# Attention and FP4 feed-forward on one core: the last group's maxima-free steps with paired scores, four banks and whole value blocks

## The chip, the cores and the metric

One Trainium2 chip; the kernel runs on one core of it. The metric is device time in microseconds (us) of one execution, lower is better. The engines are named as the profile names them: PE (TensorE, the matrix engine), PEld (its weight loads), DVE (VectorE), ACT (ScalarE), POOL (GpSimd), SP (SyncE, which here issues every DMA).

## The reference

```
x: (4, 1024, 128) float32;  16 heads of size 8
xn  = layernorm(x)
qkv = xn @ W_qkv.T + b_qkv
att = softmax(q @ k.T / sqrt(8)) @ v          per batch and head, 1024 x 1024 scores
out = x + att @ W_out.T + b_out + ffn(xn)
ffn: fp4_linear(silu(fp4_linear(xn, w_gate)) * fp4_linear(xn, w_up), w_down)
fp4_linear quantizes both operands in blocks of 16 to eight magnitudes, then multiplies
```

## The kernel before

A first stage (about 140 us) normalises x, projects queries, keys and values, and runs the gate and up projections of the feed-forward part. The rest is attention. It goes over 16 **groups**: group G is batch G // 4 and four of its heads. A group has 16 **steps** s: step s takes half s // 8 of the 1024 queries (512 of them) and block s % 8 of the keys (128 of them), for four heads. A step, on the engines:

- PE computes four transposed score tiles (`scores`, L1022), bf16, 51 rows deep: 48 rows of split query and key parts and three rows that subtract the row maximum. Each fills one PSUM bank, 128 x 512. Two of the heads have their operands on SBUF partitions from 0 (parity 0), two on partitions from 64 (parity 1). `ORDER = (1, 3, 0, 2)` takes the two heads of parity 1 first and then the two of parity 0.
- ACT takes the exponential of each tile into `probs` (L871), four slots of a step each.
- PE multiplies `probs` by the value block (`weigh`, L1057), fp32, four heads side by side in four column strips of 32; the denominators come out of the same matmul. A step's `weigh` is done one step later, in two parts of 256 queries each, and accumulates over eight steps in `obank`. After steps 7 and 15 ACT copies `obank` out (`evacuate`, L889).
- PE also computes the scores once more untransposed (`row_scores`, L993) for the row maxima, 12 steps (`LEAD`) ahead, and DVE reduces them (L683). In the last group these maxima are done after step 3, as there is no next group.
- Steps 4 to 7 carry one piece of the last feed-forward product each (`ffn_job`): a transposition (L1037) or a product with the down weights (L1040), which ACT copies out (L880, L882).

A step of PE is written as two halves: maxima, scores, maxima, scores, then `weigh` of one part of the step before. At steps 1 and 9 (`s % BT == 1`) both parts of `weigh` stand in the second half, since ACT must copy `obank` out first. Score tiles and ffn pieces take the three banks `bank[0..2]` by turns; `ring_wait` holds PE until the tile that had the bank has been read by ACT.

The output projection is woven into the last group. `project(c, tiles)` (L1085) multiplies 128-token tiles of the attention output by W_out, four tiles to a chunk c, eight chunks. `PROJ_STEPS = (7, 8, 10, 11, 12, 13, 15)` gives one whole chunk to each of seven steps, two tiles in each half of the step; chunk 7 comes after the loop. Chunks 6 and 7 belong to the last batch, and their last four heads come by a second matmul (L1089) straight from the last group's `o_e`, which DVE has divided by denominators (`normalise_last`, L739 and L741) that PE has spread over the partitions (`spread_denominators`, L1067). The first 12 or 16 heads of a batch come back from DRAM by DMA (`load_batch`, L321 and L323, into `late`), and DVE multiplies them by the reciprocal denominators (`normalise`, L731). DVE adds the residual to each projected chunk (`add_residual`, L748) into one of two buffers, and SP stores it (L328).

In the last group SP issues in this order: the sums of the group before, batch 0, its denominators, the row maxima of half 1, batches 1 and 2, the reciprocal denominators of group 14 (L314); then batch 3 when those have landed, and the eight results.

Of the kernel before, what the change touches and what calls it, by code (L numbers as in the profile page):

```python
# [9 lines left out]
ACT = mybir.ActivationFunctionType  # L10
# [33 lines left out]

STEPS = 2 * BT
LEAD = 12
PROJ_STEPS = (7, 8, 10, 11, 12, 13, 15)
PSLOTS = 4
STACK_DMAS = 4
HB = CT * FF // BLOCK  # L50
# [20 lines left out]
def build(nc, x, wqkv, bqk_in, bv_in, wout, bout, wgate, wup, wdown, out):  # L71
# [10 lines left out]
    with ExitStack() as ctx:  # L82
# [45 lines left out]
        spread = sb("spread", [P, P], F32)  # L128
        att = carve("h_all", 2, 512)
        arec = carve("h_all", 2, 512)  # L130
        res = carve("h_all", 2, CT * P)
        WN = 6 * P + FF
        w_nat = carve("probs", 1, WN)[:, 0, :]
        w_a, w_b = (carve("probs", 1, WN)[:, 0, :] for i in range(2))
# [3 lines left out]
        amax = sb("amax", [P, 4, CW // BLOCK], F32)  # L138
        amax_h = sb("amax_h", [P, 4, CT * FF // BLOCK], F32)

        h_a = late[:, 0, 0:2, :].rearrange("p b t -> p (b t)")[:, 0:CT * FF]
        h_b = late[:, 0, 2:4, :].rearrange("p b t -> p (b t)")[:, 0:CT * FF]
        xn = carve("late", 2, CW)
        xq = carve("late", 2, CW)
        xnT = carve("late", 2, CW)
# [54 lines left out]
        out_ready, out_done = sem("out_ready"), [sem(f"out_done{half}") for half in range(2)]  # L200

        def blocks(ap):
            return ap.rearrange("p (n k) -> p n k", k=BLOCK)
# [33 lines left out]
        def _(sp):  # L237
# [85 lines left out]
                sp.dma_start(rdenT[0:heads * HS, b, :], rd.unsqueeze(1).to_broadcast([heads, HS, T])).then_inc(oT_in[b], 16)  # L323

            def store_result(c):
                half = c % 2
                sp.wait_ge(out_ready, c + 1)
                sp.dma_start(out_t[:, c * CT:(c + 1) * CT, :],  # L328
                             res[:, half, :].rearrange("p (n c) -> p n c", n=CT)).then_inc(out_done[half], 16)

            def group(G, par, first, last):
                if not last:
                    wait(sp, score_psum, G * ENTRIES)
                    load_stacks(G + 1, 1 - par)
                if not first:
                    store_sums(G - 1, 1)
                if last:
                    sp.wait_ge(rden_out, (GROUPS - GB) * 16)
                    sp.wait_ge(hq_ready, CHUNKS)
                    load_batch(0)  # L340
                    load_dens(G - 1, 1 - par)
                max_rows(G, 1, par)
                if last:
                    for b in range(1, B - 1):
                        load_batch(b)
                elif not first:
                    load_dens(G - 1, 1 - par)
                if not last:
                    store_sums(G, 0)
                if not first:  # L350
                    store_rdens(G - 1, 1 - par)
                if not last:
                    max_rows(G + 1, 0, 1 - par)
# [16 lines left out]
            load_batch(B - 1, GB - 1)  # L370
            for c in range(CHUNKS):
                store_result(c)
            for half in range(2):
                sp.wait_ge(out_done[half], 16 * B)


        @block.gpsimd
# [110 lines left out]
        def _(dve):  # L488
# [255 lines left out]
            def add_residual(c):  # L744
                dve.wait_ge(proj_psum, (c + 1) * CT)
                dve.wait_ge(res_ready, 2 * (c + 1))
                wait(dve, out_done[c % 2], c // 2 * 16)
                nc.vector.tensor_tensor(res[:, c % 2, :].rearrange("p (n c) -> p n c", n=CT),  # L748
                                        mxbank[c % 2][:, 0:512].rearrange("p (n c) -> p n c", n=CT),
                                        x_all[:, c * CT:(c + 1) * CT, :], ALU.add).then_inc(out_ready, 1)  # L750

            for b in range(B - 1):
                normalise(b, P)
            for c in range(CHUNKS - 2):
                if c == 2:
                    for n in range(2):
                        normalise_last(0, n)
                if c == CHUNKS - 4:
                    normalise(B - 1, (GB - 1) * HG * HS)
                add_residual(c)  # L760
            add_residual(CHUNKS - 2)
# [6 lines left out]
        def _(act):  # L768
# [95 lines left out]
            def exps(G, s):  # L864

                for j in range(HG):
                    e = entry(s, j)
                    act.wait_ge(score_psum, G * ENTRIES + (e + 1))
                    if j == 0:
                        wait(act, pv_done, G * STEPS + s - PSLOTS + 1)  # L870
                    nc.scalar.activation(probs[:, slot(G, s), ORDER[j], :], bank[e % 3][:, :], ACT.Exp,  # L871
                                         scale=SCALE).then_inc(probs_ready, 1)

            def ffn_job(G, par, s):


                e, n = entry(s, HG), s - FIRST_JOB
                act.wait_ge(score_psum, G * ENTRIES + (e + 1))
                if n % 2 == 0:
                    nc.scalar.activation(hqT, bank[e % 3][:, 0:3 * P], ACT.Copy).then_inc(probs_ready, 1)  # L880
                else:
                    nc.scalar.activation(ffn[:, 2 * par + n // 2, :], bank[e % 3][:, 0:P],  # L882
                                         ACT.Copy).then_inc(probs_ready, 1)

            def evacuate(G, half):
# [23 lines left out]
        def _(pe):  # L909
# [99 lines left out]
            def ring_wait(G, e):  # L1009

                wait(pe, probs_ready, G * ENTRIES + (e - (1, 1, 4)[e] if e < 3 else e - 2))

            def scores(G, par, s, js):

                half, st = s // BT, s % BT
                for j in js:
                    e = entry(s, j)
                    ring_wait(G, e)  # L1020
                    p, i = ORDER[j] % 2, ORDER[j] // 2
                    nc.tensor.matmul(bank[e % 3][:, :],  # L1022
                                     kst[64 * p:64 * p + SROWS, par, st // CT, i, st % CT * P:(st % CT + 1) * P],
                                     qst[64 * p:64 * p + SROWS, par, half, i, :],
                                     start=True, stop=True).then_inc(score_psum, 1)

            def ffn_job(G, par, s, chunks):


                e, n = entry(s, HG), s - FIRST_JOB  # L1030
                dst = bank[e % 3]
# [12 lines left out]
            def weigh(G, par, s, part):  # L1044
# [10 lines left out]
                cols = slice(part * 256, (part + 1) * 256)  # L1055
# [4 lines left out]
                if part == 1:  # L1060
                    m.then_inc(pv_done, 1)

            def spread_denominators(half):
# [6 lines left out]
            def project(c, tiles=range(CT)):  # L1070
# [11 lines left out]
                for k in tiles:  # L1082
# [6 lines left out]
                        m = nc.tensor.matmul(dst, att[:, half, k * P:(k + 1) * P], wout_last[:, :], start=False, stop=True)  # L1089
                    m.then_inc(proj_psum, 1)  # L1090

            def group(G, par, first, last, chunks):
                for s in range(STEPS):
                    if last and s == BT + 2:
                        spread_denominators(0)
                    if s % BT == 0:
                        pe.wait_ge(qrow_in, (G * 2 + s // BT + 1) * 32)

                    for part in range(2):
                        for k in (2 * part, 2 * part + 1):  # L1100
                            maxima_step(G, par, s, last, (k,))
                            scores(G, par, s, (k,))
                        if last and s in PROJ_STEPS:
                            project(PROJ_STEPS.index(s), (2 * part, 2 * part + 1))
                        if s % BT == 1:

                            for piece in range(2 * part):
# [5 lines left out]
                    if FIRST_JOB <= s < FIRST_JOB + JOBS:  # L1113
                        ffn_job(G, par, s, chunks)
                if last:
                    for part in range(2):
                        weigh(G, par, STEPS - 1, part)

            pe.wait_ge(stacks_in, 16 * STACK_DMAS)
            for k in range(LEAD):  # L1120
# [13 lines left out]
def slot(G, s):  # L1134

    return s % PSLOTS
# [34 lines left out]
```

## Time and profile before

| | us |
|---|---|
| median of three runs | 809.69 (808.08 to 809.86) |
| the profiled execution, its own time | 809.05 |
| its span, first to last instruction | 807.3 |
| last group, step 5 begins (PE) | 757.03 |
| last group, last copy of `obank` begins (ACT) | 795.84 |

The profile's times are counted from the start of the span. Busy time of a matmul record covers its whole way through the array, so records overlap and sums of them are more than the time that they take; the distance from one start to the next, and the pieces of the chain that ended last, are what they cost.

### The profile page before, as it was taken

The numbers are of one execution on the slowest core, as the hardware profiler recorded it, in microseconds if no ns is written. First come the engines' busy times: TensorE is split into PE (matmuls) and PEld (weight loads), VectorE is DVE, ScalarE is ACT, GpSimd is POOL, SyncE is SP. The second block draws the span as 40 slices with busy tenths as digits, with TensorE's granted clock in tenths as the row PEclk, the third lists the DMA queues.
The fourth block names the chain that finished last, engine by engine and source line by source line (L and its number), as shares of the span: only waits on it lengthen the run. The fifth ranks groups of instructions, "written<-read, shape, count | busy, mean of one in ns | idle before, by whom it ended". The sixth has DMA issues, their size and how long they took to land.

```text
span 807.3 us, 17008 instructions
## 1 busy us (share of the span) xinstructions
PE 744.5 (92%) x6815; PEld 244.2 (30%) x6815; DVE 739.8 (92%) x862; ACT 650.6 (81%) x1254; POOL 170.5 (21%) x227
## 2 busy tenths in 40 slices
PE   2688868999999999999999999999999999999996
PEld 1355531222222222222222222222222223232343
DVE  7898989999999999999999999999999999999453
ACT  2576730799999999999899989998999899989862
POOL 4200014021512151215121512151215121510100
PEclk9699985799999999999999999999999999999997
DMA  5145430202020202020202020202020202020451
GB/s 150 46 137 192 162 129 6 38 15 56 18 56 17 55 18 57 17 56 17 56 17 56 18 55 18 56 17 57 17 57 19 55 19 54 28 46 17 122 144 53
DMA packets 53039, 44.87 MB, mean 56 GB/s; under 512 B 20048, under 2 KB 41824, under 8 KB 52960
## 3 DMA queue, kind: packets, MB, share of 16 engines
q1 hardware_dynamic: 52960, 43.78, 22.1%
q8 instruction: 54, 0.88, 0.4%
q14 instruction: 25, 0.20, 0.1%
HBM read 20.14 MB, written 23.58 MB: 54 GB/s over the span
## 4 chain that ended last, share of the span: by engine, by line
DVE 57%; PE 36%; SPq 2%; issue 2%; DMA 2%; ACT 1%; ACTq 0%
DVE mx L683 47%; PE obank L1057 13%; PE mxbank L993 12%; PE bank L1022 3%; PE bank L1040 3%; DVE amax_h L608 2%; SPq L277 2%; PE mxbank L1085 1%; DMA stacks_dram<-qk_p 1%; PE bank L1037 1%; PE mxbank L959 1%; PE mxbank L961 1%; DVE stats L492 1%; DVE amax_h L617 1%; DVE late L581 1%
## 5 line engine op out<-in xcount | busy, mean ns | idle before, releaser
L871 ACT ACTIVATE probs<-bank 128x512 f32<-128x512 f32 x1024 | 552.3, 599 | 70.0 <-PE bank L1022 57.1
L683 DVE TENSOR_REDUCE mx<-mxbank 128x1 f32<-128x1024 f32 x512 | 591.0, 1211 | 16.4 <-PE mxbank L993 16.4
L993 PE MATMUL mxbank<-kst,qst 48*128 48x512 bf16 x1024 | 319.1, 393 | 21.1 <-DVE mx L683 18.2
L1057 PE MATMUL obank<-probs,v_g 128*32 128x256 f32 x4096 | 321.0, 391 | 0.0
L1022 PE MATMUL bank<-qst,kst 51*128 51x512 bf16 x1024 | 317.1, 384 | 0.7 <-ACT probs L871 0.7
L1057 PEld LDWEIGHTS obank<-probs,v_g 128*32 128x32 f32 x4096 | 84.2, 108 | 195.9 <-issue 117.3
L993 PEld LDWEIGHTS mxbank<-kst,qst 48*128 48x128 bf16 x1024 | 57.2, 94 | 235.0 <-DVE mx L683 178.0
L1022 PEld LDWEIGHTS bank<-qst,kst 51*128 51x128 bf16 x1024 | 60.2, 94 | 27.0 <-ACT probs L871 25.4
L451 POOL TENSOR_TENSOR mrow<-mxT,zero 128x32 bf16<-128x32 f32 x32 | 8.1, 252 | 245.3 <-DVE mxT L691 245.3
L221 POOL TENSOR_TENSOR late<-h_all,amax_h 128x1408 f32<-128x1408 f32 x8 | 20.7, 2588 | 143.6 <-DVE amax_h L622 143.6
L415 POOL TENSOR_TENSOR late<-late 128x1408 f32<-128x1408 f32 x8 | 25.4, 3170 | 60.0 <-DVE late L228 60.0
L443 POOL COPY v_g<-v_all 128x288 f32<-128x288 f32 x16 | 7.3, 453 | 111.4 <-PE obank L1057 111.4
L959 PE MATMUL mxbank<-wguT,late 128*128 128x352 f32 x64 | 26.4, 495 | 4.5 <-ACT late L828 3.0
L1040 PE MATMUL bank<-wdT,wguT 128*128 128x128 f32 (+1 forms) x192 | 29.9, 292 | 0.0
L834 ACT ACTIVATE probs<-mxbank 128x352 f32<-128x352 f32 x32 | 14.1, 460 | 19.4 <-PE mxbank L961 19.4
L1040 PEld LDWEIGHTS bank<-wdT,wguT 128*128 128x128 f32 (+1 forms) x192 | 23.8, 190 | 13.2 <-ACT probs L871 13.2
L417 POOL TENSOR_TENSOR late<-late 128x1408 f32<-128x1408 f32 x8 | 25.4, 3174 | 0.6
L961 PE MATMUL mxbank<-wguT,late 128*128 128x352 f32 x64 | 25.0, 472 | 0.0
L596 DVE TENSOR_TENSOR h_all<-probs,mxbank 128x352 f32<-128x352 f32 x32 | 15.9, 516 | 9.8 <-ACT probs L834 9.8
L882 ACT ACTIVATE ffn<-bank 128x128 f32<-128x128 f32 x32 | 8.9, 278 | 18.6 <-PE bank L1040 18.6
L889 ACT ACTIVATE o_e<-obank 128x512 f32<-128x512 f32 x32 | 19.3, 603 | 2.1 <-PE obank L1057 2.1
L221 POOL TENSOR_TENSOR hq<-late,amax_h 128x1408 f32<-128x1408 f32 x8 | 20.7, 2589 | 0.1
(106 smaller groups left out, 439.7 us busy)
## 6 DMA issues: line engine op xcount, KB each, us to landing
stacks_dram<-qk_p SPq DMA_DIRECT2D x96, 128.0 KB
o_dram<-o_e SPq DMA_DIRECT2D x30, 256.0 KB, 2.1
qst<-stacks_dram SPq DMA_DIRECT2D x32, 192.0 KB, 3.9
kst<-stacks_dram SPq DMA_DIRECT2D x32, 192.0 KB, 4.6
x_all<-in_x SPq DMA_DIRECT2D x4, 512.0 KB, 5.4
out_y<-h_all SPq DMA_DIRECT2D x8, 256.0 KB, 3.4
rowmax_dram<-mrow SPq DMA_DIRECT2D x96, 8.0 KB
late<-o_dram SPq DMA_DIRECT2D x3, 512.0 KB, 4.9
```

Of the source, the lines that this page charges most:

```text
L221: return engine.tensor_tensor(blocks(dst), blocks(src), scale.unsqueeze(2).to_broadcast([P, n, BLOCK]), ALU.mult)
L415: nc.gpsimd.tensor_tensor(h_a, h_a, h_b, ALU.add).then_inc(h_step, 1)
L417: nc.gpsimd.tensor_tensor(h_a, h_a, h_b, ALU.subtract).then_inc(h_step, 1)
L683: nc.vector.tensor_reduce(mx[:, half, col:col + 1], mxbank[n % 2][:, :], AX_X, ALU.max).then_inc(max_read, 1)
L871: nc.scalar.activation(probs[:, slot(G, s), ORDER[j], :], bank[e % 3][:, :], ACT.Exp, scale=SCALE).then_inc(probs_ready, 1)
L889: nc.scalar.activation(o_e[:, half, :], obank[:, :], ACT.Copy).then_inc(o_evac, 1)
L959: nc.tensor.matmul(mxbank[k % 2][:, 0:FF], xqT[:, c % 2, k * P:(k + 1) * P], wguT[:, 0, 0:FF], start=True, stop=True)
L961: nc.tensor.matmul(mxbank[k % 2][:, 512:512 + FF], xqT[:, c % 2, k * P:(k + 1) * P], wguT[:, 1, 0:FF], start=True, stop=True).then_inc(gat ...
L993: m = nc.tensor.matmul(mxbank[n % 2][:, s * 512:(s + 1) * 512], qst[64 * p:64 * p + KROWS, par, half, i, t * P:(t + 1) * P], kst[64 * p:64 ...
L1022: nc.tensor.matmul(bank[e % 3][:, :], kst[64 * p:64 * p + SROWS, par, st // CT, i, st % CT * P:(st % CT + 1) * P], qst[64 * p:64 * p + SRO ...
L1040: m = nc.tensor.matmul(dst[:, 0:P], hqT[0:rows, j * P:(j + 1) * P], wdT[0:rows, j, :], start=(j == 0), stop=(j == 2))
L1057: m = nc.tensor.matmul(obank[32 * k:32 * k + 32, cols], v_g[:, par, st, k, :], probs[:, slot(G, s), k, cols], start=(st == 0 and part == 0 ...
```

## The change

The steps 5 to 15 of the last group (`LATE = 5`) get an order of their own.

- Their scores are taken in the order heads 1, 0, 3, 2 (`LATE_ORDER`), so that neighbours are of different parity.
- Their tiles go by turns over four banks: the three from before and the upper half of `mxbank[1]`, in which maxima are no longer computed. The waits of `ring_wait` follow that.
- `weigh` is done whole, 512 queries a matmul, between the first two and the last two scores of a step. In step 9 all four scores and the projection come first.
- The projection goes in units of two tiles (`UNITS`): one in each of the steps 5 to 7, two in steps 8 and 9, one in each of the steps 10 to 15, and the last unit of chunk 6 after the last `weigh`.
- The two scratch areas of the feed-forward rounding move within `late`, so that batches 0 and 1 can be loaded early: batch 0 in group 7, batch 1 in group 11, batch 2 at the start of the last group. DVE multiplies batch 2 after it has added the residual of chunk 1; its `normalise_last(0)` moves from ahead of chunk 2 to ahead of chunk 4.
- The results have eight buffers in place of two, with one semaphore.

```diff
+LATE = STEPS - LEAD + 1
+LATE_ORDER = (1, 0, 3, 2)
+UNITS = {5: 1, 6: 1, 7: 1, 8: 2, 9: 2, 10: 1, 11: 1, 12: 1, 13: 1, 14: 1, 15: 1}
-        res = carve("h_all", 2, CT * P)
+        res = carve("h_all", CHUNKS, CT * P)
-        h_a = late[:, 0, 0:2, :].rearrange("p b t -> p (b t)")[:, 0:CT * FF]
-        h_b = late[:, 0, 2:4, :].rearrange("p b t -> p (b t)")[:, 0:CT * FF]
+        h_a = late[:, 0, 2:4, :].rearrange("p b t -> p (b t)")[:, 0:CT * FF]
+        h_b = late[:, 1, 2:4, :].rearrange("p b t -> p (b t)")[:, 0:CT * FF]
+        def ring(G, e):
+            at = e - entry(LATE, 0)
+            if G < GROUPS - 1 or at < 0:
+                return bank[e % 3]
+            if at % 4 == 3:
+                return mxbank[1][:, 512:1024]
+            return bank[(entry(LATE, 0) + at % 4) % 3]
...
-                    load_batch(0)
+                    load_batch(B - 2)
                     load_dens(G - 1, 1 - par)
                 max_rows(G, 1, par)
-                if last:
-                    for b in range(1, B - 1):
-                        load_batch(b)
-                elif not first:
+                if not first and not last:
                     load_dens(G - 1, 1 - par)
+                if G % GB == GB - 1 and GB < G < GROUPS - 1:
+                    b = G // GB - 1
+                    sp.wait_ge(rden_out, (b + 1) * (GB * 16))
+                    load_batch(b)
...
-            for b in range(B - 1):
+            for b in range(B - 2):
                 normalise(b, P)
             for c in range(CHUNKS - 2):
                 if c == 2:
+                    normalise(B - 2, P)
+                if c == CHUNKS - 4:
                     for n in range(2):
                         normalise_last(0, n)
-                if c == CHUNKS - 4:
                     normalise(B - 1, (GB - 1) * HG * HS)
...
+                at = e - entry(LATE, 0)
+                if G == GROUPS - 1 and at == 3:
+                    pe.wait_ge(max_read, GROUPS * 32)
+                elif G == GROUPS - 1 and at > 3:
+                    pe.wait_ge(probs_ready, G * ENTRIES + e - 3)
...
+            def project_units(s):
+                done = sum(UNITS[t] for t in UNITS if t < s)
+                for u in range(done, done + UNITS[s]):
+                    project(u // 2, (u % 2 * 2, u % 2 * 2 + 1))
+
+            def late_step(G, par, s):
+                if s == BT + 2:
+                    spread_denominators(0)
+                scores(G, par, s, (0, 1))
+                if s % BT == 1:
+                    scores(G, par, s, (2, 3))
+                    project_units(s)
+                    weigh(G, par, s - 1, 0, whole=True)
+                else:
+                    weigh(G, par, s - 1, 0, whole=True)
+                    scores(G, par, s, (2, 3))
+                    project_units(s)
...
                 if last:
-                    for part in range(2):
-                        weigh(G, par, STEPS - 1, part)
+                    weigh(G, par, STEPS - 1, 0, whole=True)
+                    project(CHUNKS - 2, (2, 3))
```

## Rows read from the trace of the kernel before

**Rows 1.** Two lines of the page: the engines, and the exponentials

```profile
PE 744.5 (92%) x6815; PEld 244.2 (30%) x6815; DVE 739.8 (92%) x862; ACT 650.6 (81%) x1254; POOL 170.5 (21%) x227
...
L871 ACT ACTIVATE probs<-bank 128x512 f32<-128x512 f32 x1024 | 552.3, 599 | 70.0 <-PE bank L1022 57.1
```

**Rows 2.** Busy us by stretch, then PEclk, DMA share and GB/s

```profile
740.00:745.00 5.00, 4.96 (x58) 1.22 (x51) 5.00 (x6) 4.82 (x10) 0.00 (x0) 1.00 0.03 5
...
780.00:785.00 5.00, 5.00 (x43) 2.37 (x42) 2.58 (x4) 3.20 (x6) 0.00 (x0) 1.00 0.40 112
```

**Rows 3.** Chain that ended last, steps with maxima: start, us, what

```profile
748.99 1.00 PE obank L1057 x16
749.99 0.32 PE mxbank L993
...
750.31 0.21 PE mxbank L993
...
750.52 0.57 PE obank L1057 x8
```

**Rows 4.** Timeline of PE, one pair of two parities: start, us

```profile
750.15 0.38 PE L993 MATMUL mxbank<-kst,qst 48*128 48x512 bf16 x1
750.15 0.38 PE L1022 MATMUL bank<-qst,kst 51*128 51x512 bf16 x1
```

**Rows 5.** Chain that ended last, steps without maxima and tail

```profile
756.62 0.48 PE bank L1037 x3
...
759.30 0.86 PE bank L1040 x6
...
771.86 0.05 issue
...
773.30 1.05 PE mxbank L1067 x2
774.35 0.54 PE bank L1022 x2
774.89 0.64 PE mxbank L1085 x4
775.53 0.57 PE obank L1057 x8
...
791.06 0.42 PE mxbank L1085 x2
791.48 0.22 PE mxbank L1089 x2
...
802.90 0.43 PE mxbank L1085 x2
```

**Rows 6.** Timeline of PE and ACT, step 5 to the last evacuation

```profile
757.03 0.60 PE L1022 MATMUL bank<-qst,kst 51*128 51x512 bf16 x2
...
776.03 0.60 PE L1022 MATMUL bank<-qst,kst 51*128 51x512 bf16 x2
776.45 1.09 ACT L871 ACTIVATE probs<-bank 128x512 f32<-128x512 f32 x2 [0.66 <-PE bank L1022]
...
795.84 0.60 ACT L889 ACTIVATE o_e<-obank 128x512 f32<-128x512 f32 x1 [1.68 <-PE obank L1057]
796.58 1.10 PE L1067 MATMUL mxbank<-o_e,spread 128*128 128x512 f32 x2 [0.81 <-ACT o_e L889]
```

**Rows 7.** Timeline of DVE and of SP's queue, last group

```profile
755.96 1.31 DVE L731 TENSOR_TENSOR late<-late 128x512 f32<-128x512 f32 x2
...
772.93 0.82 SPq L321 DMA_DIRECT2D late<-o_dram  x1
...
775.01 1.75 DVE L739 RECIPROCAL h_all<-mxbank 128x256 f32<-128x256 f32 x1
```

**Rows 8.** Windows of the first stage and the tail, columns as in Rows 2

```profile
50.00:55.00 5.00, 3.97 (x23) 2.78 (x22) 4.90 (x10) 4.61 (x11) 0.00 (x0) 1.00 0.53 168
...
130.00:135.00 5.00, 4.43 (x9) 0.61 (x10) 4.97 (x7) 0.00 (x0) 0.05 (x1) 0.50 0.00 0
```

More of the change, by code:

```diff
@@ L199, in build, with order @@
         last_step, last_ready = sem("last_step"), sem("last_ready")
-        out_ready, out_done = sem("out_ready"), [sem(f"out_done{half}") for half in range(2)]
+        out_ready, out_done = sem("out_ready"), sem("out_done")
+        def ring(G, e):
[5 more added lines that the diff above has]
+            return bank[(entry(LATE, 0) + at % 4) % 3]
+        def order(G, s):
+            return LATE_ORDER if G == GROUPS - 1 and s >= LATE else ORDER
         def blocks(ap):
@@ L325, in store_result @@
             def store_result(c):
-                half = c % 2
                 sp.wait_ge(out_ready, c + 1)
                 sp.dma_start(out_t[:, c * CT:(c + 1) * CT, :],
-                             res[:, half, :].rearrange("p (n c) -> p n c", n=CT)).then_inc(out_done[half], 16)
+                             res[:, c, :].rearrange("p (n c) -> p n c", n=CT)).then_inc(out_done, 16)
             def group(G, par, first, last):
@@ L372, in _ @@
                 store_result(c)
-            for half in range(2):
-                sp.wait_ge(out_done[half], 16 * B)
+            sp.wait_ge(out_done, 16 * CHUNKS)
         @block.gpsimd
@@ L746, in add_residual @@
                 dve.wait_ge(res_ready, 2 * (c + 1))
-                wait(dve, out_done[c % 2], c // 2 * 16)
-                nc.vector.tensor_tensor(res[:, c % 2, :].rearrange("p (n c) -> p n c", n=CT),
+                nc.vector.tensor_tensor(res[:, c, :].rearrange("p (n c) -> p n c", n=CT),
                                         mxbank[c % 2][:, 0:512].rearrange("p (n c) -> p n c", n=CT),
                                         x_all[:, c * CT:(c + 1) * CT, :], ALU.add).then_inc(out_ready, 1)
-            for b in range(B - 1):
+            for b in range(B - 2):
                 normalise(b, P)
@@ L870, in exps @@
                         wait(act, pv_done, G * STEPS + s - PSLOTS + 1)
-                    nc.scalar.activation(probs[:, slot(G, s), ORDER[j], :], bank[e % 3][:, :], ACT.Exp,
+                    nc.scalar.activation(probs[:, slot(G, s), order(G, s)[j], :], ring(G, e)[:, :], ACT.Exp,
                                          scale=SCALE).then_inc(probs_ready, 1)
@@ L879, in ffn_job @@
                 if n % 2 == 0:
-                    nc.scalar.activation(hqT, bank[e % 3][:, 0:3 * P], ACT.Copy).then_inc(probs_ready, 1)
+                    nc.scalar.activation(hqT, ring(G, e)[:, 0:3 * P], ACT.Copy).then_inc(probs_ready, 1)
                 else:
-                    nc.scalar.activation(ffn[:, 2 * par + n // 2, :], bank[e % 3][:, 0:P],
+                    nc.scalar.activation(ffn[:, 2 * par + n // 2, :], ring(G, e)[:, 0:P],
                                          ACT.Copy).then_inc(probs_ready, 1)
@@ L1009, in ring_wait @@
             def ring_wait(G, e):
-                wait(pe, probs_ready, G * ENTRIES + (e - (1, 1, 4)[e] if e < 3 else e - 2))
+                at = e - entry(LATE, 0)
[4 more added lines that the diff above has]
+                else:
+                    wait(pe, probs_ready, G * ENTRIES + (e - (1, 1, 4)[e] if e < 3 else e - 2))
             def scores(G, par, s, js):
@@ L1020, in scores @@
                     ring_wait(G, e)
-                    p, i = ORDER[j] % 2, ORDER[j] // 2
-                    nc.tensor.matmul(bank[e % 3][:, :],
+                    p, i = order(G, s)[j] % 2, order(G, s)[j] // 2
+                    nc.tensor.matmul(ring(G, e)[:, :],
                                      kst[64 * p:64 * p + SROWS, par, st // CT, i, st % CT * P:(st % CT + 1) * P],
@@ L1030, in ffn_job @@
                 e, n = entry(s, HG), s - FIRST_JOB
-                dst = bank[e % 3]
+                dst = ring(G, e)
                 if n == 0:
@@ L1042, in ffn_job, with weigh @@
                 m.then_inc(score_psum, 1)
-            def weigh(G, par, s, part):
+            def weigh(G, par, s, part, whole=False):
                 half, st = s // BT, s % BT
@@ L1054, in weigh @@
                     pe.wait_ge(probs_ready, G * ENTRIES + (entry(s, HG - 1) + 1))
-                cols = slice(part * 256, (part + 1) * 256)
+                cols = slice(0, 512) if whole else slice(part * 256, (part + 1) * 256)
                 for k in range(HG):
@@ L1059, in weigh @@
                                          stop=(st == BT - 1), skip_group_check=True)
-                if part == 1:
+                if part == 1 or whole:
                     m.then_inc(pv_done, 1)
@@ L1090, in project @@
                     m.then_inc(proj_psum, 1)
+            def project_units(s):
[10 more added lines that the diff above has]
+                    weigh(G, par, s - 1, 0, whole=True)
+                else:
+                    weigh(G, par, s - 1, 0, whole=True)
+                    scores(G, par, s, (2, 3))
+                    project_units(s)
             def group(G, par, first, last, chunks):
                 for s in range(STEPS):
-                    if last and s == BT + 2:
-                        spread_denominators(0)
                     if s % BT == 0:
                         pe.wait_ge(qrow_in, (G * 2 + s // BT + 1) * 32)
-                    for part in range(2):
+                    if last and s >= LATE:
+                        late_step(G, par, s)
+                    for part in range(0 if last and s >= LATE else 2):
                         for k in (2 * part, 2 * part + 1):
@@ L1102, in group @@
                             scores(G, par, s, (k,))
-                        if last and s in PROJ_STEPS:
-                            project(PROJ_STEPS.index(s), (2 * part, 2 * part + 1))
                         if s % BT == 1:
@@ L1115, in group @@
                 if last:
-                    for part in range(2):
-                        weigh(G, par, STEPS - 1, part)
+                    weigh(G, par, STEPS - 1, 0, whole=True)
+                    project(CHUNKS - 2, (2, 3))
             pe.wait_ge(stacks_in, 16 * STACK_DMAS)
```

1 line of the change is left out of this document (removed).

## The prediction

> **What bounds the kernel now.** I read the page first, for the engines as a whole: PE and DVE at 92% each, ACT at 81% [rows 1]. Such shares mix stages, so I then cut the last group into windows. In the steps with maxima DVE is busy for all of 5 us and PE for 4.96 of 5. In the steps without them PE stays at 5.00 of 5 while ACT falls to 3.20 and DVE to 2.58 [rows 2]: there PE alone sets the pace. The chain of waits agrees: from 754 to 795.8 nearly all its pieces are PE's, each ending where the next begins. So what the change is worth is PE time between the start of step 5 at 757.03 and the last copy of `obank` at 795.84 [rows 6], 38.8 us, as long as PE stays the bound. Nothing before step 5 should move.
>
> **What pieces of PE cost.** Two scores of one parity, as now, cost 0.54 [rows 5]. In the steps with maxima four matmuls of 512 columns, two pairs of opposite parity, cost 0.32 + 0.21 = 0.53 [rows 3], because the two of a pair start together [rows 4]. The 0.21 is the stream of 512 columns; the other 0.11 is the change to the fp32 product that follows. A lone pair therefore costs 0.32. The two parts of `weigh` cost 0.57 each when apart, 1.00 when together [rows 3]; a whole block streams the same columns with one changeover, so I take 1.00 to 1.02. A projection unit (two tiles) costs 0.64, the spreading 1.05, the ffn pieces 0.48 and 0.86 [rows 5]. A unit of chunk 6 costs 0.42 + 3 x 0.22 = 1.08 [rows 5].
>
> A step with a projected chunk now is 2 x (0.54 + 0.64 + 0.57) = 3.50. A new step with one unit is pair 0.32, `weigh` 1.02, pair 0.32 less 0.02, unit 0.64: 2.28.
>
> The Trainium skill ("TensorE: Matmul & The Clock Gate", Part 3: Row/col tiling) has it that matmuls in distinct row groups run concurrently and those in one row group do not; by its figure of about 4 ns an extra tile the pair would cost 0.32 too.
>
> **Where ACT takes over.** At 2.28 the step is close to ACT's own time, so the loop between the two must be walked. `weigh(s-1)` starts when the fourth exponential of step s-1 has ended. Scores 2 and 3 of step s stand behind it. An exponential starts 0.42 to 0.43 after its score starts (776.03 to 776.45), the two together take 1.09 [rows 6], and PE starts 0.05 after they end [rows 5]. The loop is 1.02 + 0.43 + 1.09 + 0.05 = 2.58 or 2.59; I use 2.58. The exponentials 0 and 1 of step s run under `weigh` and do not count: their scores were given ahead of it. So a step with one unit and nothing else takes 2.58, not 2.28, and 0.3 of ACT idle remains in each. Two units (2.92) or an ffn piece make PE the bound again.
>
> **Step by step, from 757.03.**
> - Step 5: 2.28 + 0.86 = 3.14. Step 6: 2.28 + 0.48 = 2.76. Step 7: 3.14. Step 8, two units: 2.92. Step 9 begins at 768.99.
> - Step 9: four scores 0.53, two units 1.28, `weigh` 1.00: 2.81. ACT's copy of `obank` is over by then, its first scores ready. It ends at 771.80.
> - Step 10: spreading 1.05, pair 0.32: `weigh(9)` starts at 773.17. ACT idles about 1.5 us ahead of its first scores.
> - From here six loops of 2.58 to `weigh(15)`: 788.65. The copy of `obank` starts 1.02 later, 789.67. Now: 795.84. Gain 6.17.
> - Tail: the second unit of chunk 6 (1.08) now stands between the last `weigh` and the spreading. It covers the 0.74 in which PE waits for the copy (795.84 to 796.58 [rows 6]) and overhangs by 0.34. Behind it the tail is the same chain.
> - Sum: 6.17 - 0.34 = 5.8 less.
>
> Against the profiled execution's own time that is 809.05 - 5.8 = 803.2 (the 1.75 outside the span are unchanged). That execution lies 0.64 under the median of the three, which would give 803.9. I say 803.5.
>
> **Edits costed at nothing.** *Data for the early units.* Step 5 needs batch 0 multiplied. DVE now does that at 755.96, after its last maximum, from data already there [rows 7]; batch 1, loaded four groups ahead, follows for 1.31, done by 758.6. The first unit starts at 757.03 + 1.64 = 758.7, chunk 1 only at step 7. Batch 2 takes the place in SP's order that batch 0 had, and is needed only at step 11. *DVE's order.* `normalise_last(0)` starts at 775.2 or so, after the unit of step 10. Two reciprocals of 1.75, two multiplications that are shorter, a `normalise` of 1.31 and an addition end by 785 at the latest; chunk 6 needs them at step 15, 786.07 + 1.34 = 787.4. Cover gone, each us late would be one us of step 15. *Batch 3.* SP issues it at 772.93 now [rows 7], behind two batches in the queue; then only behind 16 KB, about 8 us sooner. It needs to be there by 780. *Early loads in groups 7 and 11.* Two issues on SP, about 1 us, between row maxima and sums; what is queued behind them is the copy of sums after step 8, needed a half group later. *Four banks.* A bank is free when the exponential four back has ended; by the walk above that is never the last wait except where `weigh` waits anyway. *Eight result buffers* take away waits of DVE, which is not the bound.
>
> **The rivals.**
> 1. *Pairs do not overlap.* If a pair alone between two fp32 products cost 0.54, a step would be 2.72, above the loop. Steps 5 to 10 lose 0.43 each (2.6), steps 11 to 15 0.14 each (0.7): 806.8. Against: they start together in the trace, though there two pairs follow each other.
> 2. *The loop closes tighter.* If ACT's latency were hidden, steps 11 to 15 would be PE's at 2.28 and gain 1.5 more: 802.0. Against: the 0.66 idle ahead of each pair of exponentials now shows ACT starting only upon the score [rows 6].
> 3. *Late data.* An addition or a batch holds back a unit by 2 to 3 us: 806. The slack of DVE's order above is at least 2 us.
> 4. *Slower: the clock.* The new loop leaves PE idle 0.3 in 2.58, step after step, where it is now never idle. If the granted clock fell to its lower level (1.2 of 2.4 GHz) at step 11, streams double: a unit's stream is 0.22 a tile pair at the upper level and 0.43 at the lower for the same two records [rows 5]. A step streams 0.43 of scores, 0.85 of `weigh`, 0.43 of unit, so 2.28 + 1.71 = 3.99, 1.4 over the loop, times five, plus 0.85 and 0.5 for what follows: 8.4, against a gain of 5.8: 812. It turns the sign if the clock is low for some four of these steps. Against: in the first stage PE is busy 3.97 of 5 at a granted clock of 1.00; the stretch that stays at 0.50 with PE busy 4.43 came after a wait and has few, stretched matmuls [rows 8]. The new steps have PE busy 88%. The rule that speaks for this rival is in the Trainium skill ("TensorE: Matmul & The Clock Gate", A second HAM failure mode: psum-queue depth-cycling): small idle gaps between groups of matmuls, bank by bank, can make the clock fall back again and again. By it the time would be that of this rival; the first stage's rows do not follow it.
>
> **How the numbers follow.** My walk 0.74, rival 1 0.07, rival 2 0.07, rival 3 0.05, rival 4 0.05, and 0.02 for no gain to be seen. Within the walk: `weigh` whole 1.00 to 1.14 (the parts apart), twelve times on the path (0 to 1.4 in all); the tail, in which the clock is low for the last matmuls, which cost about twice what they would at the upper level (0.43 against 0.22 for two), so up to 0.9 either way if it falls elsewhere; and the runs themselves, which spread over 1.8. That makes 802.3 to 805.2 for the walk. With rivals 1 to 3 in, 801.7 to 806.8. About 0.2%, 1.6 us, is what a measurement can tell from no change. Faster by more than that: 0.92; within it 0.03; slower 0.05.
>
> **What would show it.** The pairs of L1022 starting together with 0.32 to the next product; L1057 with 512 columns, 1.02 from start to next score; steps 11 to 15 repeating at 2.58 with ACT idle 0.3 once a step; step 9 beginning near 769.0; the last copy of `obank` near 789.7; granted clock 1.00 until after it. A period other than 2.58, a unit that waits for DVE, or a lower clock before 790 would prove the walk wrong at that step.

## The result, and where the time went

| | before | changed |
|---|---|---|
| median, us | 809.53 (808.08 to 809.86) | 803.01 (802.61 to 803.44) |
| the profiled execution, own time / span | 809.05 / 807.3 | 803.35 / 801.6 |
| first copy of `obank` by ACT | 169.13 | 170.36 |
| step 5 of the last group begins | 757.03 | 758.45 |
| last copy of `obank` | 795.84 | 790.18 |
| stretch between these two | 38.81 | 31.73 |
| from there to the end of the span | 11.4 | 11.4 |

The ratio is 0.9923, 95% interval 0.9906 to 0.994: 6.5 us faster by the medians. The prediction said 803.5, faster, by a walk through the steps.

The times in the lower rows are those of one profiled execution of each kernel.

The chain that ended last in the changed kernel shows the new steps (start, us, what):

```profile
758.51 0.32 PE bank L1045 x2
758.84 0.99 PE obank L1080 x8
759.83 0.32 PE bank L1045
760.15 0.00 PE mxbank L1045
760.15 0.64 PE mxbank L1108 x4
760.80 0.67 PE bank L1063 x6
...
768.67 1.09 PE mxbank L1108 x8
...
778.80 1.07 PE obank L1080 x8
779.87 0.37 PE bank L1045 x2
780.24 0.05 ACT probs L887
780.28 0.44 issue
780.72 0.60 ACT probs L887
781.32 0.04 issue
781.36 1.07 PE obank L1080 x8
```

Against [rows 5], where two scores cost 0.54, a pair now costs 0.32 and its second member 0.00. A whole block is 0.99 against two parts of 0.57. From step 10 on the chain is no longer PE's alone: each step passes through ACT. The third exponential starts 0.37 behind the piece's start of its score (0.43 by the timelines, 779.80 to 780.23), the fourth starts 0.05 + 0.44 = 0.49 after the third and lasts 0.60, and PE starts 0.04 after it ends. Two starts of `weigh` are 781.36 - 778.80 = 2.56 apart. The step of before took 3.50.

ACT's timeline shows the same loop: 0.49 idle once a step, ahead of the third exponential.

```profile
777.66 1.08 ACT L887 ACTIVATE probs<-bank 128x512 f32<-128x512 f32 x2 [0.49 <-PE bank L1045]
778.63 0.60 ACT L887 ACTIVATE probs<-mxbank 128x512 f32<-128x512 f32 x1
779.12 0.61 ACT L887 ACTIVATE probs<-bank 128x512 f32<-128x512 f32 x1
780.23 1.08 ACT L887 ACTIVATE probs<-bank 128x512 f32<-128x512 f32 x2 [0.49 <-PE bank L1045]
```

The windows of the changed kernel answer to [rows 2] and [rows 8] (busy us of PE, PEld, DVE, ACT, POOL, then PEclk, DMA share, GB/s):

```profile
75.00:80.00 5.00, 4.10 (x8) 2.47 (x9) 3.00 (x7) 1.80 (x4) 0.00 (x0) 0.66 0.54 191
780.00:785.00 5.00, 4.58 (x34) 1.72 (x32) 2.46 (x5) 4.13 (x8) 0.00 (x0) 1.00 0.18 52
```

At 780 PE has fallen from 5.00 to 4.58 of 5 and ACT risen from 3.20 to 4.13, with the granted clock still at 1.00. The first row is the one surprise: in the first stage, which the change does not touch in its work, the clock fell once more in this execution (0.66 in this window, 1.00 in the same window of before). That is why everything up to step 5 came late, by 1.23 at the first copy of `obank` and by 1.42 at step 5. Of the fourteen profiled executions here, three have such a fall between 75 and 80 us (the changed kernel, e7, e10), and their first copy of `obank` came at 170.36 to 171.07; in the other eleven it came at 168.56 to 169.49. So the stretch gained 7.08 us, and this execution gave 1.4 back ahead of it. The last 0.2 of the 1.4 grew evenly over the groups, a hundredth of a us in each, with no jump at groups 7 and 11.

### The profile page after: what moved, and what is told of

The parts are those of the page before. It is cut to its first block, busy times and chain, and to the rows that moved or that the text cites. A ratio compares the mean times of both kernels' runs of the same rounds, so it can differ in the third digit from the quotient of the medians.

```text
span 801.6 us, 16815 instructions
## 1 busy us (share of the span) xinstructions
PE 738.0 (92%) x6719; PEld 241.1 (30%) x6719; DVE 740.4 (92%) x862; ACT 649.9 (81%) x1254; POOL 170.9 (21%) x227
## 4 chain that ended last, share of the span: by engine, by line
DVE 57%; PE 35%; issue 2%; SPq 2%; DMA 2%; ACT 2%; ACTq 0%
DVE mx L699 48%; PE obank L1080 13%; PE mxbank L1009 12%; PE bank L1063 3%; PE bank L1045 2%; DVE amax_h L624 2%; SPq L293 2%; DMA stacks_dram<-qk_p 1%; PE mxbank L975 1%; PE bank L1060 1%; PE mxbank L977 1%; DVE stats L508 1%; DVE amax_h L633 1%; DVE late L597 1%; PE mxbank L1108 1%
## 5 line engine op out<-in xcount | busy, mean ns | idle before, releaser
L1080 PE MATMUL obank<-probs,v_g 128*32 128x256 f32 (+1 forms) x4000 | 319.1, 396 | 1.1 <-ACT probs L887 1.0
L1045 PE MATMUL bank<-qst,kst 51*128 51x512 bf16 x1013 | 312.5, 384 | 0.1
L1080 PEld LDWEIGHTS obank<-probs,v_g 128*32 128x32 f32 x4000 | 82.0, 108 | 195.0 <-issue 115.8
L612 DVE TENSOR_TENSOR h_all<-probs,mxbank 128x352 f32<-128x352 f32 x32 | 15.9, 517 | 10.8 <-ACT probs L850 10.8
L763 DVE TENSOR_TENSOR h_all<-mxbank,x_all 128x512 f32<-128x512 f32 x8 | 5.5, 689 | 21.7 <-PE mxbank L1108 15.5
```

Of the source, the lines that this page charges most:

```text
L1045: nc.tensor.matmul(ring(G, e)[:, :], kst[64 * p:64 * p + SROWS, par, st // CT, i, st % CT * P:(st % CT + 1) * P], qst[64 * p:64 * p + SROW ...
```

## The experiments

"Stretch" is always the time from the first score of step 5 to the last copy of `obank`, read from the run's own trace; it leaves out what the first stage does. It is one execution of each run. Where no unit waits for DVE it repeats closely (38.81 and 38.80 for before and e6, 31.73 twice for the changed kernel). The ratio is to the kernel before on the same chip, with its 95% interval.

| run | edit | stretch | median | ratio (interval) |
|---|---|---|---|---|
| e1 | changed, one parity | 34.43 | 804.29 | 0.9923 (0.9909 to 0.9938) |
| e2 | changed, `weigh` in halves | 32.01 | 802.17 | 0.9902 (0.9886 to 0.9918) |
| e3 | changed, scores first | 30.87 | 800.45 | 0.9878 (0.9863 to 0.9892) |
| e4 | changed, three banks | 32.92 | 803.76 | 0.9921 (0.9904 to 0.9937) |
| e5 | e3, three banks | 38.66 | 809.13 | 0.9992 (0.9982 to 1.0002) |
| e6 | before, data part | 38.80 | 809.09 | 0.9982 (0.996 to 1.0005) |
| e7 | changed, late loads | 35.86 | 806.09 | 0.995 (0.9936 to 0.9965) |
| e8 | before, pairs | 40.87 | 808.55 | 0.999 (0.9973 to 1.0007) |
| e9 | changed, scores first from step 10 | 30.00 | 800.72 | 0.9888 (0.9873 to 0.9903) |
| e10 | e9, spreading later | 29.84 | 801.03 | 0.9892 (0.9876 to 0.9907) |
| e11 | before, pairs and data | 35.35 | 806.01 | 0.9955 (0.9941 to 0.9968) |
| e12 | the changed kernel again | 31.73 | 802.13 | 0.9908 (0.9893 to 0.9924) |

The whole time holds more than the stretch. From the last copy of `obank` to the end it took 11.4 to 11.5 us in all executions but those of e1 and e3, where it took 10.8 and 10.7: there the granted clock was still 1.00 at the start of the last projection, whose three pieces in the chain cost 1.07 (e1) and 0.95 (e3) against 1.61 in the changed kernel. That hides part of e1's loss. Its ratio is the changed kernel's own first one, 0.9923, though its stretch is 2.7 longer; against e12 its median is 2.2 longer.

**e1, the pairs taken back out.**

```diff
-LATE_ORDER = (1, 0, 3, 2)
+LATE_ORDER = (1, 3, 0, 2)
```

> The changed kernel with neighbours of one parity again (heads 1, 3, 0, 2), all else kept. Stretch = first score of step 5 to the last copy of obank, 31.7 us in the changed kernel, 38.8 before. If the overlap of the two parities carries the gain of the PE-bound steps and the loop with ACT sets the rest: a pair costs 0.54 in place of 0.32, so steps 5 to 8 lose 0.43 each, step 9 0.53, step 10 0.22, and the six loops go from 2.56 to PE's sum of 2.72, 0.16 each: 3.4 us more, stretch 35.1, time 806.4. Rival, the gain comes from whole blocks and fewer changeovers, and the pairs hardly matter: under 1 us more.

The stretch grew by 2.7, not 3.4. Its timeline of PE (start, us of the records):

```profile
777.32 1.07 PE L1080 MATMUL obank<-probs,v_g 128*32 128x512 f32 x8
778.32 0.60 PE L1045 MATMUL bank<-qst,kst 51*128 51x512 bf16 x2
778.85 0.71 PE L1108 MATMUL mxbank<-woutT,late 128*128 128x128 f32 x4
779.50 0.39 PE L1045 MATMUL mxbank<-qst,kst 51*128 51x512 bf16 x1
779.73 0.38 PE L1045 MATMUL bank<-qst,kst 51*128 51x512 bf16 x1
780.03 1.06 PE L1080 MATMUL obank<-probs,v_g 128*32 128x512 f32 x8
```

The two scores start 0.23 apart, 778.32 to 778.85 is 0.53 for a pair, and the period is 780.03 - 777.32 = 2.71 with no wait: PE's sum. The loops were sized right. A pair costs 0.21 less when it overlaps, and in the loops only 0.15 of the 0.43 per step was PE's to save. What the expectation had wrong is step 9: it put 0.53 on its four scores, and they cost 0.54 in this order too (770.40 to 770.94; 0.53 in the changed kernel). Steps 5 to 9 took 15.56 against 13.86, which is four steps at 0.42. So the order pays where two scores stand alone; why it does not matter among four is not shown.

**e2, `weigh` in halves.** `weigh(s-1, part 0)`, scores 2 and 3, the unit, `weigh(s-1, part 1)`; in step 9 both halves last.

> The changed kernel with weigh in its two halves again, the first between the pairs of scores, the second after the projection. Theory (in steps 10 to 15 a loop of PE and ACT is the bound, which holds the whole block and one idle of ACT): the loop shrinks to 0.57 + 0.43 + 1.09 + 0.05 = 2.14, PE's sum of 2.42 becomes the bound, so each of six loops gains 0.14 against 2.56, while the PE-bound steps 5 to 8 lose a changeover of 0.14 each; together about 0.2 us faster or the same, 803.0 within 0.5, and ACT's idle no longer ahead of the third exponential at a fixed 0.5. Rival (PE's sum is the bound throughout, so that a whole block saves a changeover in all eleven steps): 1.4 us slower, 804.4.

```profile
775.64 0.64 PE L1080 MATMUL obank<-probs,v_g 128*32 128x256 f32 x8
776.21 0.39 PE L1045 MATMUL bank<-qst,kst 51*128 51x512 bf16 x2
776.53 0.71 PE L1108 MATMUL mxbank<-woutT,late 128*128 128x128 f32 x4
777.17 0.64 PE L1080 MATMUL obank<-probs,v_g 128*32 128x256 f32 x8
777.75 0.39 PE L1045 MATMUL mxbank<-qst,kst 51*128 51x512 bf16 x1
777.75 0.39 PE L1045 MATMUL bank<-qst,kst 51*128 51x512 bf16 x1
778.06 0.64 PE L1080 MATMUL obank<-probs,v_g 128*32 128x256 f32 x8
```

The period is 778.06 - 775.64 = 2.42, as worked out: in the steps from 10 on, halves are faster than whole blocks, because scores 2 and 3 then wait for half a block only. The ffn and two-unit steps give it back. The stretch is 0.28 longer than the changed kernel's, where 0.2 shorter was expected; the rival's 1.4 is out. An ffn step took 3.28 against 2.95. So the whole blocks, which look like the plain saving of the change, are worth 0.3 of the 7.1 here.

**e3, all scores ahead of `weigh`.** In every late step scores 2 and 3 come right behind 0 and 1.

> The changed kernel with all four scores of a step ahead of weigh in every late step, as step 9 has it. Theory (loop bound): the third and fourth exponential no longer wait for weigh, ACT has no idle, and a step costs PE's sum 0.53 + 0.99 + 0.64 = 2.16 in place of the loop of 2.56: 0.40 in each of six loops; steps 5 to 8 save a changeover of 0.1 each: 2.8 us faster, stretch 28.9, time 800.2. Rival (weigh would then wait for the fourth exponential and for scores 2 and 3 behind it, the same loop in another order): no gain, 803.0; its sign is an idle of PE ahead of scores 2 and 3 as long as before.

The stretch is 0.86 shorter, not 2.8. From `weigh(9)` to the last copy it took 14.54 against 16.50: the loop is gone there, though a step took 2.18 and 2.32 by turns and not 2.16 (e10 has the reason). But steps 5 to 9 took 14.74 against 13.86, for a wait that I had not seen:

```profile
757.90 0.39 PE L1045 MATMUL bank<-qst,kst 51*128 51x512 bf16 x1 [0.26 <-ACT wguT L896]
```

In an ffn step five tiles share four banks. The third score needs the bank whose ffn piece ACT has only just copied, and the whole block then stands behind it. Step 5 became 3.28 (757.25 to 760.53) against 2.95.

**e4, three banks.** `ring` gives `bank[e % 3]`, `ring_wait` as before the change.

> The changed kernel with three banks by turns in place of four. Theory: in its order a tile may be written when the exponential three back has ended, which for scores 0 and 1 is past by the time the projection ends, and for 2 and 3 by the time weigh ends; the fourth bank is worth nothing here, stretch 31.7 within 0.3, time 803.0 within 0.7. Rival (banks are what lets pairs overlap): second scores of pairs start late, a step near 2.8 to 3.0, 2 us slower or more.

The loops stayed at 2.56. The 1.2 us came from elsewhere. In step 7 the second score waited for its bank (0.3). Step 9, with four scores in a row, stood still for its fourth: it took 3.54 against 2.62. My expectation had looked at the loops only.

```profile
770.21 0.39 PE L1039 MATMUL bank<-qst,kst 51*128 51x512 bf16 x1 [0.53 <-ACT probs L885]
```

The kernel before has the same wait in its step 9:

```profile
771.91 0.39 PE L1022 MATMUL bank<-qst,kst 51*128 51x512 bf16 x1 [0.67 <-ACT probs L871]
```

**e5, e3 with three banks**, to see the same in every step.

> All four scores ahead of weigh, as in the run before with that order, but with three banks by turns. The fourth score must now wait for the first exponential of its own step. Theory (banks pay only where an order puts four scores together): the first exponential ends 0.43 + 0.60 after the first score, so the fourth starts 1.08 after it in place of 0.22, and a step becomes 1.08 + 0.32 + 0.99 + 0.64 = 3.0 in place of 2.25; six loops 4.7 us more and steps 5 to 8 up to 0.8 each: stretch 35.5 to 39 against 30.9, time 805 to 808. Rival (three banks cost what they cost in the changed kernel's order, 1.2 us): 801.7.

```profile
777.18 1.06 PE L1074 MATMUL obank<-probs,v_g 128*32 128x512 f32 x8
778.18 0.71 PE L1102 MATMUL mxbank<-woutT,late 128*128 128x128 f32 x4
778.82 0.60 PE L1039 MATMUL bank<-qst,kst 51*128 51x512 bf16 x3
779.90 0.39 PE L1039 MATMUL bank<-qst,kst 51*128 51x512 bf16 x1 [0.47 <-ACT probs L885]
780.21 1.07 PE L1074 MATMUL obank<-probs,v_g 128*32 128x512 f32 x8
```

The fourth score starts 1.08 after the first, the period is 3.03, the stretch 7.8 longer than e3's. By the order around it, a fourth bank is worth nothing (the changed order's loops), 1.2 us (its whole stretch) or 7.8 us (scores first in every step).

**e6, the data part alone** on the kernel before.

> The kernel before with the data part of the change alone: scratch moved, batches 0 and 1 loaded in groups 7 and 11, batch 2 first in the last group, eight result buffers; steps, banks, weigh and projection as before. Theory (PE is the bound of the stretch, and the 1.4 us by which step 5 began later in the changed kernel lie in the first stage, where the granted clock fell once more): stretch 38.8, step 5 later by no more than 0.2 beyond what the first copy of obank already shows, time equal to before within 0.2%. Rival (early loads delay the groups in which they stand): a step in the times of the copies of obank after group 7 or 11, 0.5 us or more.

The stretch is 38.80, that of before is 38.81. The early loads and the eight buffers gain nothing and cost nothing by themselves.

**e7, the changed kernel with the loads late.**

> The changed kernel with batches 0 to 2 loaded in the last group again, in the old order on SP, all else kept. Theory (the early loads are what lets units 0 to 4 go early): batch 1 is there only some 10 us after step 5 begins, DVE takes it before the residual of chunk 0, so the unit of chunk 2 in step 8 waits; about 1.2 us more, stretch 33, time 804.3. Rival (the data was never in the way at one unit a step): no difference, stretch 31.7.

4.1 us longer, three times what was expected. PE waits for the residual that stands behind batch 1 on DVE, and what follows is slow (PE's timeline):

```profile
772.29 0.68 PE L1106 MATMUL mxbank<-woutT,late 128*128 128x128 f32 x4 [2.35 <-DVE h_all L761]
772.90 0.39 PE L1043 MATMUL mxbank<-qst,kst 51*128 51x512 bf16 x1
772.91 0.64 PE L1043 MATMUL bank<-qst,kst 51*128 51x512 bf16 x3
773.48 2.07 PE L1106 MATMUL mxbank<-woutT,late 128*128 128x128 f32 x8
775.48 1.67 PE L1078 MATMUL obank<-probs,v_g 128*32 128x512 f32 x8
```

The two units cost 2.00 against 1.09 and the block 1.60 against 0.99: beside the wait of 2.35 the rest is the clock, which was at 0.50 from 773.4 to 776.7. This execution, 808.17, lies 2.1 above the median of its seven, but that is the first stage (first copy of `obank` at 171.07), not the stretch. The median is 3.1 and 4.0 above the two medians of the changed kernel; by the ratios to before it is 2.2 and 3.4 us.

**e8, the pairs alone** on the kernel before.

> The kernel before with the order of heads 1, 0, 3, 2 in steps 5 to 15 of the last group and nothing else of the change. Theory (PE's sum is the bound of that stretch): each pair 0.22 shorter, a step 0.44, ten steps of eleven (step 14, without a chunk, is then ACT's at 2.14): 4.4 us less, stretch 34.4, time 4.4 under before. Rival (three banks and the projection between pairs keep pairs from overlapping): under 2 us less.

The profiled execution is slower than before, 811.55 against 809.05, and its stretch is 2.1 longer, though each pair is cheaper. PE reaches the projection of step 10 early. That needs the residual of chunk 0, which stands behind batch 2 on DVE, and DVE gets batch 2's data and reciprocals only at 774.39: PE waits 2.51 (`[2.51 <-DVE h_all L753]` on the first projection record). Its windows:

```profile
774.00:776.00 2.00, 0.00 (x0) 0.00 (x0) 1.61 (x3) 1.03 (x2) 0.00 (x0) 1.00 0.00 0
776.00:778.00 2.00, 1.57 (x12) 1.13 (x12) 2.00 (x3) 0.00 (x0) 0.00 (x0) 0.60 0.77 220
778.00:780.00 2.00, 2.00 (x14) 1.00 (x6) 1.97 (x3) 0.79 (x2) 0.00 (x0) 0.50 0.95 229
...
782.00:784.00 2.00, 2.00 (x15) 1.08 (x15) 0.69 (x1) 1.00 (x2) 0.00 (x0) 0.69 0.11 34
784.00:786.00 2.00, 2.00 (x20) 1.24 (x18) 1.29 (x3) 1.49 (x3) 0.00 (x0) 1.00 0.37 110
```

PE stands still at a granted clock of 1.00; then the clock goes to 0.50 (1.2 of 2.4 GHz) while PE is fully busy again, and is back at 1.00 from 783.2. So one wait of 2.5 us costs PE twice. The Trainium skill ("TensorE: Matmul & The Clock Gate", Part 1: The HAM clock gate) says of the clock that "the default state is throttled, and activity releases the throttle"; these rows agree, in that the clock falls after the wait and returns with PE busy. The execution shown is not a typical one: it lies 3.0 above the median of ten, which spread from 807.42 to 813.74, and its first stage was not late. The median lies 1.6 under before's, and the ratio's interval holds 1. How long PE waited in the other nine is not on record, but e11 below, which is e8 with the data there in time, has a ratio lower by 0.0035, or 2.8 us. So most of what the pairs gain is eaten by what they run into.

**e9, scores first from step 10 on, and e10, the spreading behind the scores of step 10.**

```diff
+                if s >= BT + 2:
+                    scores(G, par, s, (2, 3))
+                    weigh(G, par, s - 1, 0, whole=True)
+                    project_units(s)
```

> The changed kernel with all four scores ahead of weigh from step 10 on alone, steps 5 to 9 as changed. In the run with that order in all late steps, steps 5 to 9 took 14.8 us against 13.9, as the early scores waited for the bank of the ffn piece, and from weigh(9) to the last copy of obank it took 14.5 against 16.5. Theory: both parts can be had: stretch 13.9 + 1.2 + 14.5 + rest, 29.9, 1.8 us less than the changed kernel, time 801.2 where that has 803.0. Rival (what steps 5 to 9 save ACT must make up for later): stretch 30.9 as with the order everywhere.

> As the run before it in this list, and spread_denominators(0) behind the scores of step 10 in place of ahead of them. With scores first, steps took 2.18 and 2.32 by turns, since ACT had 1.6 us of idle at step 10 and then was just too late in every second step. Theory: the exponentials of step 10 run under the spreading, ACT is ahead of PE from there on, every step costs PE's 2.17: 0.4 us less, stretch 29.5. Rival (moving it changes nothing, as PE's sum is the same): 29.9.

e9 took both parts: stretch 30.00, and a median 1.4 us under that of the changed kernel on the same chip (e12), with no overlap of their runs (800.28 to 800.83, 801.58 to 802.96). It beats both kernels. It does not beat e3 by the whole time: 800.72 and 0.9888 against 800.45 and 0.9878, as the end of e3's profiled execution was 0.7 shorter. The 0.87 between the two is seen in the stretch only.

e10 did not make every step 2.17:

```profile
778.14 0.75 PE L1045 MATMUL bank<-qst,kst 51*128 51x512 bf16 x3
778.82 1.06 PE L1080 MATMUL obank<-probs,v_g 128*32 128x512 f32 x8
779.81 0.71 PE L1108 MATMUL mxbank<-woutT,late 128*128 128x128 f32 x4
780.46 0.39 PE L1045 MATMUL mxbank<-qst,kst 51*128 51x512 bf16 x1
780.46 0.60 PE L1045 MATMUL bank<-qst,kst 51*128 51x512 bf16 x3
781.00 1.07 PE L1080 MATMUL obank<-probs,v_g 128*32 128x512 f32 x8
```

Starts of `weigh` are still 2.18 and 2.32 apart by turns, as in e9; the 0.16 of the stretch is all that it gave. The reason is a bank. The records of the last three scores span 0.75 in one step and 0.60 in the next: in the long one the last score starts 0.15 late, at about 778.50. Its bank is the one that the fourth exponential of the step before has just read, which ended at 776.88 + 1.57 = 778.45 (ACT's timeline):

```profile
776.88 1.57 ACT L887 ACTIVATE probs<-bank 128x512 f32<-128x512 f32 x3
778.56 0.60 ACT L887 ACTIVATE probs<-mxbank 128x512 f32<-128x512 f32 x1
```

Behind a long step the fourth score comes late enough by itself, so the wait shows in every second step. ACT is not at its limit: its four exponentials take 2.07, and it idles 0.11 and 0.26 by turns. The bound is the way round the four banks; a fifth was not tried.

**e11, pairs and data together** on the kernel before.

> The kernel before with the order of heads 1, 0, 3, 2 in the late steps and the data part (early loads, eight buffers) together, three banks, weigh in halves, whole chunks as before. Alone, the data part left the stretch at 38.8, and the order let PE run ahead of the data: it waited 2.5 us for batch 2 in step 10 and went on at the lower granted clock. Theory: together PE never waits, the clock stays up, and the order is worth its 4.0 to 4.4 us: stretch 34.4 to 34.8. Rival (the order is worth little with three banks and halves): stretch over 36.5.

PE never waits for DVE, its clock is 1.00 in all windows of the stretch, and a step with a chunk takes 3.07, that is 0.43 under before's 3.50. The stretch is 35.35, a gain of 3.46, where 4.0 to 4.4 was expected: in steps 5 and 6 the second pair waits for exponentials and saves 0.2 each in place of 0.4, and step 9 waits for its fourth score and saves nothing.

**e12, the changed kernel again.**

> The changed kernel once more, on the chip of the three runs beside it, so that they can be set against it: stretch 31.7, and 0.992 of the time before.

The stretch is 31.73 to the hundredth, while the first copy of `obank` came at 169.11, 1.25 earlier than in the other execution of the same code. So the late start of step 5 was the execution's, not the kernel's. The ratio, 0.9908, stands for 7.5 us, near the 7.08 of the stretch; the first measurement's interval and this one's overlap.

## Why the prediction came out

Point by point, by the steps of the walk:

- **Pairs 0.32, block 1.00 to 1.02, loop 2.58.** Measured 0.32, 0.99 and 2.56. e1, e2 and e5 changed the loop's members, and the periods of 2.71, 2.42 and 3.03 came out as worked out; e3's did not (2.25 in the mean for 2.16), for the bank. From step 10 to the last copy the walk has 17.87 and the trace 17.87, with some luck: six loops were 0.12 shorter, and the copy started 1.14 and not 1.02 after the last `weigh`. One step of the walk is wrong: it left ACT 0.3 of idle in each loop and made that a sign to look for. ACT's idle is 0.49; 0.3 is the loop less PE's sum, so PE's. That PE's sum is not the bound from step 10 on is shown: e2's halves have a larger sum (2.42 against 2.28) and a shorter period.
- **Steps 5 to 9: 14.77.** Measured 13.86 (758.45 to 772.31); this term was mis-sized by 0.9. A unit ahead of an ffn piece or of another unit was charged a changeover that is not there: the ffn product costs 0.67 behind a unit where it cost 0.86 behind `weigh` [rows 5], two units 1.09 and not 1.28. Only a change between scores, column strips and the full array costs 0.1 to 0.2 (a pair 0.32 or 0.22, half a block 0.57 or 0.43, a unit 0.64 or 0.45). The Trainium skill ("TensorEngine Tiling (Array Packing)", Key Properties) has it that a change of tiling mode drains the engine; by that rule neighbours of one mode have no such price, and the rows agree.
- **Nothing moves before step 5.** True of the work: e6 shows it with 38.80 and no jump. The profiled execution was 1.4 late there. The walk gave 803.2 for this execution, and it took 803.35: steps 5 to 9 were 0.9 and the tail 0.4 shorter than foreseen, and the late start added 1.4. That errors of opposite sign cancel to 0.2 is luck; without the late start the walk would have been 1.3 too high.
- **The tail.** The last copy to the end is 11.4 in both. The overhang of the moved unit, put at 0.34, is 0.05 at the first reciprocal (1.92 after the copy against 1.87): the unit starts 0.14 ahead of the copy, and the spreading costs 0.88 behind it, not 1.11. The last three pieces of projection were 0.05 shorter, as the clock fell while they ran.
- **Edits costed at nothing.** Here the sum was right and the reasons too weak. The early data gains nothing for the kernel before (e6), but without it the changed kernel loses 4.1 of its 7.1 us in the profiled execution of e7, and 2 to 4 by the medians and ratios. The prediction put the price of losing this cover at a us for a us; with the clock behind the wait it is nearly two (4.1 for a wait of 2.35 in e7, 5.5 for 2.51 between e8 and e11). The four banks were called never the last wait, and PE "now never idle". Neither holds at step 9: before, PE stood still there for 0.67, and the walk's 0.53 for four scores in a row needs the fourth bank (e4: 1.2 us).
- **The rivals.** Pairs without overlap: e1 is that case, 34.43. A tighter loop: out for this order, had by another (e3, e9). The slower clock: not by the 0.2 of idle PE in each step, with which it stays at 1.00 (the rule cited for this rival is not borne out here), but real behind a single wait of 2.4 us.

What the parts add: data alone 0.0, pairs on top of it 3.46, and banks, whole blocks and units together 3.62. Of this, taking back the banks alone costs 1.19 and the whole blocks alone 0.28. The units were never taken back by themselves: that the rest is theirs, above all the 1.08 of the one that left the stretch, is argued and not shown.

## What to carry to other kernels

When one engine's sum drops below a loop between two engines, cost the loop: what stands between a result and the instruction that feeds the other engine counts in full, and moving the producer ahead of the long block is worth more than making the block cheaper. A step that gets faster meets its data earlier; if the data is not there, the gain turns into a wait, and on PE into a stretch at half clock behind it, so move the loads first. And compare stretches of the trace, not whole times alone, where the first stage moves by more than a us from one execution to the next and the end by 0.7; but a stretch is one execution, and where an engine waits for a transfer it can be far from the median (e8).

## What the hardware showed that I had not expected

- A wait of 2.35 or 2.51 us in a stretch that is busy otherwise was followed by 3.4 us (e7) or 6.8 us (e8) at a granted clock of 0.50, although PE was busy at once, in e7 for 1.1 us before the clock fell; gaps of 0.2 us in every 2.56 left it at 1.00 for 15 us.
- The same code passed the first stage with clock falls of different length: first copy of `obank` from 168.56 (e6) to 171.07 (e7).
- The whole `weigh` block of 512 columns takes less than twice a half of 256: 0.99 against 0.57, as two halves without a change between them do (1.00, [rows 3]).
- Two scores of one parity alone cost 0.53 and two of both parities 0.32, but four in a row cost 0.53 or 0.54 in either order (step 9 of the changed kernel and of e1).
